# Spectra of tokens: a row-transform table of 128 columns of which 65 are used, copies without scaling, scaling per batch on ACT, the normed tokens' addition on POOL

## The edit

The table's tile gets 128 columns; the 63 beyond the 65 loaded ones are set to 0. A row transform multiplies with all 128 and fills a PSUM bank; ACT copies the 65 used columns of each token without scaling, as soon as they are there, and scales `o1` per batch afterwards, in two operations, the first of which adds the constant mode's shift (VectorE did this before). The normed tokens' addition goes from VectorE to POOL, and VectorE multiplies one chunk ahead of its statistics. VectorE's group norms come after chunks 1, 3 and 5 instead of 2, 5 and 8. The clearing of one element row of `z` moves ahead, and the Gram products take mode 0 next to last.

```diff
+    KW = P
-        rows = s.sb("rows", [P, KA])
+        rows = s.sb("rows", [P, KW])
+        NORMS = (1, 3, 5)
-                    for dst, src in ((rows[:, :], tabs["rows_all"]), ...
+                    for dst, src in ((rows[:, 0:KA], tabs["rows_all"]), ...
 POOL
+            step.mark(pool.memset(rows[:, KA:KW], 0.0))
-            for b in range(B):
+            def deviations(b):
                 pool.wait_ge(gv_ready, b + 1)
                 pool.tensor_tensor(gp[:, b:b + 1], gv[:, b:b + 1], gh[:, :], ALU.pow).then_inc(gp_ready, 1)
+            def shifted(j):
+                dst = hn[:, j % HB, :, :]
+                pool.wait_ge(multiplied, j + 1)
+                pool.tensor_tensor(dst, dst, rowsc[:, j // CB, 1, :].unsqueeze(1).broadcast_to([P, CH, C]), ALU.add
+                                   ).then_inc(hn_ready, 1)
+            deviations(0)
+            for j in range(NC):
+                shifted(j)
+                if j in NORMS:
+                    deviations(NORMS.index(j) + 1)
 TensorE
-                    last = pe.matmul(ps[u % 4][:, r * KA:(r + 1) * KA], hg[:, u * R + r, :], rows[:, :],
+                    last = pe.matmul(ps[u % 4][:, r * KW:(r + 1) * KW], hg[:, u * R + r, :], rows[:, :],
                                      start=True, stop=True)
...
-            pe.wait_ge(copied, UNITS)
             pe.wait_ge(k_fixed, B)
...
             pe.wait_ge(z_read, NZU)
+            for k in range(KA):
+                if k not in (0, h, 2 * h):
+                    pe.matmul(ps_g[:, 0:BT], z[:, k, :], z[:, k, :], start=(k == 1), stop=False)
             pe.wait_ge(z_fixed, 1)
-            for k in range(KA):
-                if k not in (h, 2 * h):
-                    pe.matmul(ps_g[:, 0:BT], z[:, k, :], z[:, k, :], start=(k == 0), stop=False)
+            pe.matmul(ps_g[:, 0:BT], z[:, 0, :], z[:, 0, :], start=False, stop=False)
             pe.matmul(ps_g[:, 0:BT], zp[:, :], zp[:, :], start=False, stop=True).then_inc(g_done, 1)
 ACT
             def row_modes(u):
-                b = u * R // T
                 act.wait_ge(done, u + 1)
+                act.copy(o1[:, :, u * R:(u + 1) * R],
+                         ps[u % 4][:, :].rearrange("p (r k) -> p k r", r=R)[:, 0:KA, :]).then_inc(copied, 1)
+
+            def scaled_modes(b):
                 act.wait_ge(norm_ready, b + 1)
-                act.activation(o1[:, :, u * R:(u + 1) * R], ps[u % 4][:, 0:R * KA].rearrange("p (r k) -> p k r", r=R),
-                               ACT.Identity, scale=colsc[:, b, 0:1]).then_inc(copied, 1)
+                act.wait_ge(copied, UNITS // B * (b + 1))
+                act.activation(o1[:, 0, batch(b)], o1[:, 0, batch(b)], ACT.Identity, bias=colsc[:, b, 1:2],
+                               scale=colsc[:, b, 0:1])
+                act.activation(o1[:, 1:, batch(b)], o1[:, 1:, batch(b)], ACT.Identity, scale=colsc[:, b, 0:1]
+                               ).then_inc(k_fixed, 1)
...
                     row_modes(UB * b + 2 * i + 1)
+                scaled_modes(b)
 VectorE
-            def normed(j):
-                b, dst = j // CB, hn[:, j % HB, :, :]
+            def multiply(j):
                 if j >= HB:
                     dve.wait_ge(saved[j % HB], 16 * (j // HB))
-                every = [P, CH, C]
-                step(TT(dst, hg[:, j * CH:(j + 1) * CH, :], rowsc[:, b, 0, :].unsqueeze(1).broadcast_to(every), ALU.mult))
-                step(TT(dst, dst, rowsc[:, b, 1, :].unsqueeze(1).broadcast_to(every), ALU.add))
-                dve.sem_inc(hn_ready, 1)
+                TT(hn[:, j % HB, :, :], hg[:, j * CH:(j + 1) * CH, :],
+                   rowsc[:, j // CB, 0, :].unsqueeze(1).broadcast_to([P, CH, C]), ALU.mult).then_inc(multiplied, 1)
+
+            def statistics(j):
+                dve.wait_ge(hn_ready, j + 1)
                 for n in range(CH):
                     step.mark(dve.bn_stats(st[:, j * CH + n, :], hn[:, j % HB, n, :]))
                 step.join()
-
-            def constant_modes(b):
-                dve.wait_ge(copied, UNITS // B * (b + 1))
-                TS(o1[:, 0, batch(b)], o1[:, 0, batch(b)], colsc[:, b, 1:2], None, ALU.add).then_inc(k_fixed, 1)
 
             group_norm_of(0)
+            multiply(0)
             for j in range(NC):
-                normed(j)
-                if j in (2, 5, 8):
-                    group_norm_of(j // 3 + 1)
-                if j in (5, 8, 10, 11):
-                    constant_modes((5, 8, 10, 11).index(j))
+                if j + 1 < NC:
+                    multiply(j + 1)
+                statistics(j)
+                if j in NORMS:
+                    group_norm_of(NORMS.index(j) + 1)
+                if j == 12:
+                    dve.wait_ge(z_read, 1)
+                    dve.memset(z[0:1, 0, :], 0.0).then_inc(z_fixed, 1)
...
             TT(sv2[:, :], sv2[:, :], sm[:, :, 1], ALU.add).then_inc(summed, 1)
-            dve.wait_ge(z_read, 1)
-            dve.memset(z[0:1, 0, :], 0.0).then_inc(z_fixed, 1)
```

More of the change, by code:

```diff
@@ L1437, in token_spectra @@
              "stored", "dch", "pch"))
-        squared, sums_done, red_ready, grouped, gv_ready, gp_ready, wide_ready, spread, norm_ready, k_fixed, hn_ready = (
+        squared, sums_done, red_ready, grouped, gv_ready, gp_ready, wide_ready, spread, norm_ready, k_fixed, multiplied, hn_ready = (
             s.sem(n) for n in ("squared", "sums_done", "red_ready", "grouped", "gv_ready", "gp_ready", "wide_ready",
-                               "spread", "norm_ready", "k_fixed", "hn_ready"))
+                               "spread", "norm_ready", "k_fixed", "multiplied", "hn_ready"))
         zeroed, w_loaded, w_ready, w_out = (s.sem(n) for n in ("zeroed", "w_loaded", "w_ready", "w_out"))
@@ L1470, in _ @@
                 if j == 1:
-                    for dst, src in ((rows[:, :], tabs["rows_all"]), (cols[:, :], tabs["gram_cols"]),
+                    for dst, src in ((rows[:, 0:KA], tabs["rows_all"]), (cols[:, :], tabs["gram_cols"]),
                                      (tcols[:, :, :].rearrange("p a k -> p (a k)"), tabs["tok_cols"])):
```

## What the kernel has to compute

```python
def _gn(v, G=32, eps=1e-5):
    B_, H_, W_, C_ = v.shape
    g = v.reshape(B_, H_, W_, G, C_ // G)
    m = jnp.mean(g, axis=(1, 2, 4), keepdims=True)
    s = jnp.var(g, axis=(1, 2, 4), keepdims=True)
    return ((g - m) / jnp.sqrt(s + eps)).reshape(v.shape)

x = x + _L1_conv_ref(_gn(x), ...)      # in it:
tokens = x.reshape(b * t, 1, H, W)
tokens_norm = instance_norm(tokens, norm1_g, norm1_b)
xft = jnp.fft.rfftn(x, axes=(-2, -1), norm='forward')   # of tokens_norm, in each fno_layer
```

## Where the time went without the edit

| what | value |
|---|---|
| time, median of 3 runs | 3863.41 us |
| the profiled execution: span | 3864.4 us |
| the core's mean granted TensorE clock | 0.883 |
| TensorE (PE) busy | 3158.9 us, 82% |
| VectorE (DVE) busy | 2993.7 us, 77% |
| ACT busy | 2599.8 us, 67% |
| POOL busy | 2377.3 us, 62% |
| first sums of the stage on TensorE | at 2131.86 us |
| first scale and shift copied on VectorE | at 2143.36 us |
| last totals of the stage on TensorE (L1656) | at 2269.79 us |
| an addition of 128x512 on POOL elsewhere (L780) | 1328 ns |

### Profiler output for the unedited kernel

How to read it: one execution, slowest core, us unless ns; L and a number is a source line. 1 busy time by engine, 2 the same in 40 slices (tenths; PEclk the granted TensorE clock), 3 DMA queues, 4 the chain that set the end, 5 groups by cost and what they waited for, 6 DMA issues and landing times. The chain is left out here.

```text
span 3864.4 us, 82478 instructions
## 1 busy us (share of the span) xinstructions
PE 3158.9 (82%) x29152; PEld 2183.1 (56%) x29152; DVE 2993.7 (77%) x5896; ACT 2599.8 (67%) x5235; POOL 2377.3 (62%) x2879
## 2 busy tenths in 40 slices
PE   7999589999999999999986876688848856678486
PEld 3766356666666666666664563366636533456455
DVE  3999579999999999999997567389858663278754
ACT  4888489999999999999984210266756363077562
POOL 2899588898898999988874000177755130044850
PEclk7999799999999999999999568677769867789698
DMA  3000100000000000000000512501000014500424
GB/s 93 24 24 26 51 4 13 24 24 24 24 24 24 24 22 17 20 24 24 23 18 23 145 40 93 207 23 29 7 5 1 1 25 142 189 5 1 121 56 126
DMA packets 271007, 172.53 MB, mean 45 GB/s; under 512 B 41648, under 2 KB 249977, under 8 KB 268537
## 3 DMA queue, kind: packets, MB, share of 16 engines
q1 hardware_dynamic: 270600, 167.25, 15.1%
HBM read 116.59 MB, written 50.60 MB: 43 GB/s over the span
## 5 line engine op out<-in xcount | busy, mean ns | idle before, releaser
L1246 DVE TENSOR_TENSOR_SCAN mam_hs<-mam_dA,mam_ps_b 128x1024 f32<-128x1024 f32 x512 | 1141.5, 2270 | 80.9 <-issue 44.0
L1162 ACT ACTIVATE mam_dA<-mam_dt,mam_A 128x496 f32<-128x496 f32 x1024 | 658.7, 710 | 0.4
L1018 PE MATMUL mam_ps_h<-mam_ident,mam_hs 128*128 128x128 f32 x4096 | 549.6, 277 | 61.2 <-ACT mam_hTb L1170 30.8
L1018 PEld LDWEIGHTS mam_ps_h<-mam_ident,mam_hs 128*128 128x128 f32 x4096 | 454.0, 142 | 226.9 <-issue 149.2
L1170 ACT COPY mam_hTb<-mam_ps_h 128x512 f32<-128x512 f32 x768 | 424.5, 589 | 95.9 <-PE mam_ps_h L1018 95.9
L1004 PE MATMUL mam_ps_b<-mam_DB,mam_dtxt 32*128 32x512 f32 x2048 | 292.5, 638 | 77.6 <-DVE mam_hs L1246 73.6
L1031 PEld LDWEIGHTS mam_ps_y<-mam_hTb,mam_WC 128*32 128x32 f32 x8192 | 208.9, 109 | 133.2 <-issue 124.3
L1031 PE MATMUL mam_ps_y<-mam_hTb,mam_WC 128*32 128x128 f32 x8192 | 276.7, 275 | 0.3 <-issue 0.3
L780 POOL TENSOR_TENSOR mam_cv<-mam_cv,mam_tap 128x512 f32<-128x512 f32 x180 | 239.1, 1328 | 14.1
L816 POOL TENSOR_TENSOR mam_WC<-mam_cp,mam_m 128x128 f32<-128x128 f32 x512 | 194.6, 411 | 19.9 <-POOL mam_cv L780 14.8
L1256 DVE COPY mam_hTb<-mam_ps_h 128x512 f32<-128x512 f32 x256 | 174.3, 681 | 37.9 <-PE mam_ps_h L1018 35.9
(11 more groups left out here) (738 smaller groups left out, 8290.4 us busy)
## 6 DMA issues: line engine op xcount, KB each, us to landing
moe_wg<-in_L_ffn_weight SPq DMA_DIRECT2D x32, 1024.0 KB, 8.2
rnn_xr<-x SPq DMA_DIRECT2D x23, 512.0 KB, 5.7
l1y_wh<-mode_weights SPq DMA_DIRECT2D x16, 544.0 KB, 3.7
gat_hg<-in_x SPq DMA_DIRECT2D x16, 512.0 KB, 7.1
h<-gat_out SPq DMA_DIRECT2D x32, 256.0 KB, 2.3
mam_ht<-h SPq DMA_DIRECT2D x128, 64.0 KB, 2.0
mam_hr<-h SPq DMA_DIRECT2D x128, 64.0 KB, 2.0
mam_xt<-in_x SPq DMA_DIRECT2D x128, 64.0 KB, 2.0
```

The costliest lines, as they stand in the source:

```text
L1018: last = pe.transpose(ps_h[n][:, q * P:(q + 1) * P], hs[:, w % 3, c:c + P], ident[:, :])
L1162: act.activation(dA[:, h, :, n, 1:], dt[:, i % 2, h, :].rearrange("p (q t) -> p q t", q=Q)[:, :, 1:], ACT.Exp, scale=A[:, h, n:n + 1]).the ...
L1246: dve.tensor_tensor_scan(hs[:, w % 3, :], dA[:, h, first:first + 2, :, :].rearrange("p q s t -> p (q s t)"), ps_b[:, 2 * (w % 2):2 * (w % ...
```

## A guess before measuring

The prediction took TensorE, at half clock in the row transforms, to bound the stage from 2144 us. It summed 39 - 6 - 2 - 2 = 29 us gained, so 3834 us, 8 times in 10 between 3820 and 3860.

## Measured

About level: a run takes 0.41% less time than it did.

The changed kernel takes 3842.47 us (median of 20 runs, 3835.21 to 3856.27) against 3860.64 us for the kernel before, measured again in 20 runs of its own. The ratio is 0.9959, with a 95% interval of 0.9949 to 0.9969: it is faster, by 16 us on average (18 us between the medians), where 29 were forecast. One of the 20 runs before took 5741.31 us and doesn't count in the ratio.

The account below looks back on a forecast made before the run.

Parts of the forecast that it names:

- 2 us down for the 128 columns: Row transforms: streaming 128 columns instead of 65 hardly lengthens each, 227 against 218 ns at half clock; +2 us.
- the 77.9 us of TensorE's busy time become 39 at full clock: Row transforms, 2146 to 2230 us: the clock likely rises from 0.50 to 2.4 GHz, a gain of 39 us.
- the sum of 29 us: Whole stage: 39 gained, less 6 for late norms, 2 for columns and 2 for scaling, so 3834 us.
- some 15 us would stay: Row stretch: if the clock rises in only part of it, some 15 us of gain stay.
- 6 us for group norms that come late: Third and fourth batch: VectorE's buffers wait for saves behind weight loads, norms come late, TensorE waits; 6 us allowed.
- the slow case: Row stretch: clock stays at 0.50; costs of 4 us, or a little more from POOL and VectorE interfering, remain: 3868 us.
- 2 us before the column transforms: Stage's end: ACT's scaling of the last batch now stands before the column transforms; about +2 us.
- TensorE to set the time to the stage's end: From 2144 us, after the waits for input, to the stage's end, TensorE sets the time.

## Review

### Why the forecast had the right sign and too large a gain

The kernel became faster because the clock rose. The row transforms, which streamed 65 columns at a granted clock of 0.50 (1.2 GHz) in the kernel before, stream 128 at 1.00 (2.4 GHz) for most of the stretch; the last 64 of them take 8.79 us instead of 13.92. With everything else of the change kept and 65 columns streamed, the clock stayed at 0.50 over 96 us and the kernel was 0.23% slower than before; with the 128 columns alone in the kernel before, the stage was 10.9 us shorter, of the 16.8 that the whole change gives. The Trainium skill, in "TensorE: Matmul & The Clock Gate", section "What's actually happening", says that the throttled clock is the default and activity releases it. The traces agree, and add that a dense stream of matmuls isn't enough here: with 65 columns TensorE was busy for 77.90 of 84 us in the kernel before and stayed at 0.50. What the columns decide is whether the clock comes back. Before the change the first 24 row transforms ran at 1.00, and the clock fell behind a wait of 1.58 us; with 128 columns it rose again after every fall. Whether 65 columns without any pause would stay at 1.00 is open.

Point by point:

- The forecast put 2 us down for the 128 columns: right, and at full clock it is less. A transform then takes 0.112 us (ACT's copies, one for eight transforms, follow each other by 0.893 us), about half of the 0.218 us at half clock with 65; for the 256 transforms that is 1 us.
- It let the 77.9 us of TensorE's busy time become 39 at full clock: right in kind, and not reached, since the clock was not full throughout. It fell in the waits for the group norms and was 0.50 and 0.54 for some 7 and 5 us behind the first two. With unused products put in these waits it stayed at 1.00 and the stage was 7.4 us shorter. This term was missing from the sum of 29 us, and is its largest error. The forecast did say that some 15 us would stay if the clock rose in part of the stretch only; that is what happened, though it gave neither a working for the 15 nor the waits for the norms as the reason.
- It allowed 6 us for group norms that come late, because VectorE would wait for saves that stand behind weight loads: the size was right by luck, the cause wrong. TensorE waited only 0.6 us for the reduction of sums, which is where late chunks would show. Each norm itself took 2.1 us longer, 6.3 in all, because a VectorE operation on 32 x 1 elements was held up until POOL's addition ended (2.22 us instead of 0.14). With the addition back on VectorE, or not begun during the norm, it took 0.14 us and TensorE's waits went from 4.1 to 2.0 us. The forecast named POOL and VectorE getting in each other's way, but only as a small extra of the slow case.
- Not foreseen: at twice the clock TensorE overtakes ACT. Eight waits of 0.5 to 0.6 us for a chunk's squares, 4.8 us in all, are new; the one of 1.58 us is gone.
- It put 2 us before the column transforms, for the scaling of the last batch: right, the wait is 2.86 us instead of 1.01.
- It took TensorE to set the time to the stage's end: true of the changed kernel, by a narrow margin, for VectorE waited 2.9 us for the last totals. With the norm made ahead of the next multiplication TensorE was 11 us faster, and VectorE ended last, 6 us behind it; with the weight loads spread between the saves as well it was 1.2 us behind.

The terms together: 39 us, less 6.3 (norms held up), 7.4 (clock), 4.8 (squares), 1.9 (scaling) and 1 (columns), is 17.6 us; the stage was measured 16.8 us shorter, and the time by 0.41%, 16 us. That the two lie so near is partly chance, for the sum leaves out smaller terms of both signs: the wait of 1.58 us that is gone and 1.4 us in the first column transforms (14.17 instead of 15.60) on the one side, the 0.6 us for the reduction on the other, and, as an estimate, some 2 us because a chunk's transforms and sums take 2.98 us at full clock without any wait (so in the kernel with squares one chunk further ahead), more than half of the 5.47 us before. Nor do the terms simply add. Taking the waits for squares away alone, or most of the wait for the scaling alone, left the stage at 132.5 us against 132.3. In the first case 1.4 us went into a wait for VectorE and 2.9 us into more time at half clock, in the second 0.5 us into longer waits for squares and 1.3 us into half clock. What decides when the clock falls and how long it stays down was not settled. In the kernel with the norm ahead of the next multiplication TensorE waited 2.0 us in each of three norms; the clock fell to 0.52 for some 3.5 us behind the first, and not at all behind the other two.

The addition on POOL, as the change makes it, costs time: with it back on VectorE and all else changed, the stage was 5.3 us shorter (126.9 us). With norms ahead of the next multiplication, squares further ahead, scaled copies, weight loads spread between saves and eight unused products in each norm wait, the kernel took 3817.84 us, a ratio of 0.9878 (0.9860 to 0.9896), and its stage 35.0 us less than before the change; the other 12 us or so of that time lie in parts of the program that these edits don't touch.

### What to carry to other kernels

Where a dense stretch of narrow matmuls runs at half clock, streaming more columns than are used can be nearly free and can bring the clock up; check it in the granted clock of that stretch, and then count every pause of TensorE, for a pause now costs its length and part of the clock behind it. What a removed wait gives may be lost again to the clock or to another engine, so judge a version by the length of the whole stage and fill the waits that can't be removed. Before work moves to POOL, look at what VectorE must do at that moment: a tiny operation on the critical path can wait for a whole addition.

### What the runs showed of the hardware

- In the changed kernel, VectorE operations with two operands in on-chip memory suffered while POOL added 128x1024 elements: the multiplication of 128x1024 took up to 1.94 us instead of 1.23, and the operation on 32x1 elements 2.22 instead of 0.14. Statistics, with one operand, stayed at 1.63 us for eight. The Trainium skill, "GPSIMD Engine Reference", section "1. Specifications", says that POOL's interfaces to that memory are shared with VectorE, with contention for its instructions in a 2-port mode or with two such inputs. For two inputs the trace agrees; the 2-port mode no run here tests.
- Once down, the clock stayed at 0.50 with 65 columns a matmul (96 us in a row), and came back up with 96 as with 128, in the same order of work. It had been 1.00 for the first 24 transforms with 65 columns in the kernel before. With eight unused products (16 passes of 0.112 us, 1.8 us) in each wait of 2.0 us it stayed at 1.00, where it had fallen to 0.51 and 0.72 without them.
- ACT's raw copy of 128x260 elements out of PSUM took 0.38 us where the scaled one took 0.48.
- Among executions of kernels that are the same up to this stage, it began at 2123.0 to 2133.6 us, so a few us of a change can't be read from one span.
